# Node parts of the first three steps made from loaded nodes, in a gated graph network's prologue

**Profiler page.** One profiled execution on the slowest core, in us unless ns is written; L12 is line 12 of the kernel. 1 busy time (PEld: TensorE's weight loads), 2 busy tenths in 40 slices (PEclk: granted clock), 3 DMA queues, 4 the chain that ended last, 5 costly groups with the idle time before them and its releaser, 6 DMA issues.

```text
span 396.5 us, 6851 instructions
## 1 busy us (share of the span) xinstructions
PE 366.2 (92%) x2173; PEld 187.9 (47%) x2173; DVE 344.4 (87%) x646; ACT 286.0 (72%) x489; POOL 240.8 (61%) x262
## 2 busy tenths in 40 slices
PE   3599999999999999999999999999998999999930
PEld 2255555554455555555555545545544444555510
DVE  7778778999987779989998978998999999787795
ACT  2577677767888687777787888768877667867742
POOL 1455445556476447574674757559877677875452
PEclk9999999999999999999999999999999999999985
DMA  9764446544465465545432333222443344545004
GB/s 245 149 132 109 107 110 130 134 108 107 110 131 133 108 124 128 123 107 121 81 66 55 57 75 57 55 53 55 87 82 82 83 87 94 100 109 104 0 0 133
DMA packets 119251, 38.95 MB, mean 98 GB/s; under 512 B 85680, under 2 KB 119088, under 8 KB 119216
## 3 DMA queue, kind: packets, MB, share of 16 engines
q1 hardware_dynamic: 119216, 38.52, 45.4%
HBM read 13.34 MB, written 4.19 MB: 44 GB/s over the span
## 4 chain that ended last, share of the span: by engine, by line
PE 67%; DVE 21%; issue 6%; ACT 3%; DMA 1%; DVEq 0%; SPq 0%; ACTq 0%
PE P_r L310 6%; PE P_r L311 6%; PE P_z L312 6%; PE P_r L312 6%; PE P_z L311 6%; PE P_z L310 6%; DVE t_sb L536 4%; PE P_hn L310 3%; PE P_agg L322 3%; PE P_agg L324 3%; PE P_hn L311 3%; PE P_hn L312 3%; PE P_in L312 3%; PE P_in L310 3%; PE P_in L311 3%
## 5 line engine op out<-in xcount | busy, mean ns | idle before, releaser
L760 POOL TENSOR_TENSOR e_sb<-z_sb,hT 128x512 f32<-128x512 f32 x80 | 101.6, 1270 | 107.4 <-ACT z_sb L418 107.3
L765 POOL TENSOR_TENSOR h_parts<-hT,h_parts 128x512 f16<-128x512 f32 x80 | 93.4, 1167 | 35.0 <-ACT h_parts L448 34.7
L418 ACT ACTIVATE z_sb<-P_z,bias_rz,scale 128x512 f32<-128x512 f32 x80 | 62.3, 779 | 57.7 <-PE P_z L312 57.1
L536 DVE SCALAR_TENSOR_TENSOR t_sb<-P_hn,scale,r_sb 128x512 f32<-128x512 f32 x80 | 59.8, 747 | 28.6 <-ACT r_sb L427 28.0
L432 ACT ACTIVATE P_in<-P_in,columns_sb,scale 128x512 f32<-128x512 f32 x80 | 59.7, 746 | 24.9 <-DVE P_in L542 24.7
L521 DVE SCALAR_TENSOR_TENSOR P_in<-z_sb,P_in 128x512 f32<-128x512 f32 x80 | 55.3, 691 | 12.5 <-ACT P_in L432 12.3
L427 ACT ACTIVATE r_sb<-P_r,bias_rz,scale 128x512 f32<-128x512 f32 x80 | 62.3, 779 | 4.2 <-PE P_r L312 3.4
L528 DVE SCALAR_TENSOR_TENSOR hT<-P_in,scale,e_sb 128x512 f32<-128x512 f32 x80 | 59.2, 740 | 0.1
L547 DVE TENSOR_TENSOR g_lo<-P_agg,g_hi 128x512 f16<-128x512 f32 x80 | 54.3, 679 | 1.6 <-ACT g_hi L439 1.6
L542 DVE TENSOR_TENSOR P_in<-P_in,t_sb 128x512 f32<-128x512 f32 x80 | 55.0, 687 | 0.1
L448 ACT CAST h_parts<-hT 128x512 f16<-128x512 f32 x80 | 48.8, 610 | 0.1
(11 more groups left out here) (108 smaller groups left out, 720.4 us busy)
## 6 DMA issues: line engine op xcount, KB each, us to landing
hT<-in_xT SPq DMA_DIRECT2D x16, 256.0 KB, 3.1
adj_sb<-in_adj SPq DMA_DIRECT2D x16, 256.0 KB, 3.9
nodes<-in_x SPq DMA_DIRECT2D x16, 256.0 KB, 3.1
out_h<-nodes SPq DMA_DIRECT2D x16, 256.0 KB, 2.5
h_nodes<-h_parts SPq DMA_TRANSPOSE x80, 3.1
w_sb<-in_w_T SPq DMA_DIRECT2D x1, 384.0 KB, 3.4
wT_sb<-in_weightT SPq DMA_DIRECT2D x1, 320.0 KB, 4.3
columns_sb<-in_columns SPq DMA_DIRECT2D x1, 35.0 KB, 4.4
```

What stands on the lines that cost most here:

```text
L418: nc.scalar.activation(z_sb[step % 2][:, :], P_z[:, :], ACT.Sigmoid, bias=column(bias_rz, 1), scale=scale_col(step, OUT)).then_inc(s_zsig, 1)
L536: nc.vector.scalar_tensor_tensor(out=t_sb[step % 2][:, :], in0=P_hn[:, :], scalar=scale_col(step, BHN), in1=r_sb[step % 2][:, :], op0=ALU. ...
L760: nc.gpsimd.tensor_tensor(e_sb[step % 2][:, :], z_sb[step % 2][:, :], hT[TILE[step]][:, :], ALU.mult).then_inc(s_e, 1)
L765: nc.gpsimd.tensor_tensor(lo(h_parts[buf(step)]), hT[TILE[step]][:, :], hi(h_parts[buf(step)]), ALU.subtract).then_inc(s_hlo, 1)
```

**Timings so far.**

| what | before |
|---|---|
| time, median of 3 | 399.52 us |
| profiled execution, its time | 398.28 us |
| its span | 396.5 us |
| TensorE (PE) busy | 366.2 us, 92% |
| VectorE (DVE) busy | 344.4 us, 87% |
| ScalarE (ACT) busy | 286.0 us, 72% |
| GpSimd (POOL) busy | 240.8 us, 61% |
| TensorE in 20 to 40 us | 20.00 of 20 us |
| TensorE in 10 to 15 us | 1.65 of 5 us |
| VectorE in 10 to 15 us | 4.17 of 5 us |

**Reference program.**

```python
A = (adj != 0).astype(x.dtype)
h = x
for l in range(5):
    m = jnp.einsum('bnd,de->bne', h, weight[l])
    agg = jnp.einsum('bij,bid->bjd', A, m)
    gi = agg @ w_ih.T + b_ih
    gh = h @ w_hh.T + b_hh
    r = jax.nn.sigmoid(i_r + h_r)      # i_*, h_*: thirds of gi, gh
    z = jax.nn.sigmoid(i_z + h_z)
    n = jnp.tanh(i_n + r * h_n)
    h = (1.0 - z) * n + z * h
y = x + h * mask[..., None]
out = (y - mean(y)) / sqrt(var(y) + 1e-5)
```

**Patch.** For steps 0, 1 and 2 the kernel no longer transposes the scaled state by DMA. It loads `x` with nodes on the partitions (`nodes`, which the residual needed later anyway) before the first steps, scales it, and splits it: tiles 0 and 1 on ScalarE and GpSimd, tile 2 on VectorE. The scales of tiles 2, 3 and 4 come in batches of one tile, partly inside steps 0 and 1. The loads are put in another order. Six transposes whose result is not used stand ahead of the first aggregate. In steps 0 to 2 the next step's aggregate stands after the n products. The start and the high part of tiles 2, 3 and 4 move into steps 1 and 2, and the first transposing DMA is that of step 3. The folds of weights shift by some steps.

```diff
 
+    DIRECT = 3
+    IDLE_TURNS = 6
+
     def buf(step):
...
     BUF_BEFORE = [max((p for p in range(s) if buf(p) == buf(s)), default=None) for s in range(STEPS)]
-    BUF_USES = [sum(buf(p) == buf(s) for p in range(s + 1)) for s in range(STEPS)]
+    BUF_USES = [sum(buf(p) == buf(s) for p in range(DIRECT, s + 1)) for s in range(STEPS)]
 
...
 
-    BATCHES = [(0, 1), (1, 2), (2, 5), (5, 8), (8, 11), (11, 14), (14, 16)]
+    BATCHES = [(0, 1), (1, 2), (2, 3), (3, 4), (4, 5), (5, 8), (8, 11), (11, 14), (14, 16)]
     BATCH_OF = [b for b, (t0, t1) in enumerate(BATCHES) for _ in range(t0, t1)]
     LARGEST = {8: 5, 9: 6, 10: 7, 11: 8, 14: 9, 15: 10, 27: 11, 28: 12, 29: 13, 31: 14, 32: 15}
-    SPREAD = {11: 3, 16: 4, 34: 5, 39: 6}
-    PEAKS = {12: 3, 17: 4, 36: 5, 41: 6}
-    EXPS = {12: 3, 17: 4, 36: 5, 41: 6}
-    SIGMAS = {13: 3, 18: 4, 37: 5, 42: 6}
-    PRODUCTS = {15: 3, 20: 4, 39: 5, 44: 6}
+    SPREAD = {11: 5, 16: 6, 34: 7, 39: 8}
+    PEAKS = {12: 5, 17: 6, 36: 7, 41: 8}
+    EXPS = {12: 5, 17: 6, 36: 7, 41: 8}
+    SIGMAS = {13: 5, 18: 6, 37: 7, 42: 8}
+    PRODUCTS = {15: 5, 20: 6, 39: 7, 44: 8}
     START = {17: 5, 18: 6, 19: 7, 21: 8, 22: 9, 23: 10, 40: 11, 41: 12, 45: 13, 46: 14, 50: 15}
-    ADJACENCY = {0: 2, 1: 3, 2: 4, 13: 5, 14: 6, 15: 7, 16: 8, 18: 9, 19: 10, 31: 11, 32: 12, 33: 13, 34: 14, 37: 15}
-    FOLD = {2: 2, 4: 3, 6: 4}
-    FOLD_HIGH = {3: 2, 5: 3, 7: 4}
-    FOLD_LOW = {4: 2, 6: 3, 8: 4}
+    ADJACENCY = {13: 5, 14: 6, 15: 7, 16: 8, 18: 9, 19: 10, 31: 11, 32: 12, 33: 13, 34: 14, 37: 15}
+    FOLD = {4: 2, 6: 3, 8: 4}
+    FOLD_HIGH = {2: 1, 5: 2, 7: 3, 9: 4}
+    FOLD_LOW = {3: 1, 6: 2, 8: 3, 10: 4}
 
...
     LOAD_ADJ = {6: 5, 7: 6, 8: 7, 9: 8, 10: 9, 11: 10, 22: 11, 23: 12, 24: 13, 25: 14, 26: 15}
-    LOAD_NODES = {12: 0, 13: 1, 14: 2, 15: 3, 16: 4, 27: 5, 28: 6, 29: 7, 30: 8, 31: 9, 32: 10,
+    LOAD_NODES = {12: 3, 13: 4, 27: 5, 28: 6, 29: 7, 30: 8, 31: 9, 32: 10,
                   33: 11, 34: 12, 35: 13, 36: 14, 37: 15}
...
             load_x(1)
+            load_adjacency(0)
+            load_nodes(0)
             sp.dma_start(columns_sb[:, :], columns).then_inc(s_columns, 16)
-            load_adjacency(0)
+            load_nodes(1)
+            load_adjacency(1)
             load_x(2)
             load_x(3)
-            load_adjacency(1)
+            load_nodes(2)
+            load_adjacency(2)
             load_x(4)
-            for t in range(2, LANES):
-                load_adjacency(t)
-            for step in range(SPLIT):
-                to_nodes(step)
+            load_adjacency(3)
+            load_adjacency(4)
             for s in range(END):
-                if s + SPLIT < STEPS:
+                if 1 <= s < STEPS - SPLIT:
+                    if s == 1:
+                        to_nodes(DIRECT)
                     to_nodes(s + SPLIT)
...
                 t, b = TILE[step], buf(step)
-                pe.wait_ge(s_node[b], 16 * BUF_USES[step])
+                if step < DIRECT:
+                    pe.wait_ge(s_nlo, min(step + 1, 2))
+                    if step == 2:
+                        pe.wait_ge(s_nlo_dve, 1)
+                else:
+                    pe.wait_ge(s_node[b], 16 * BUF_USES[step])
                 if LAYER[step] == 0:
...
                 if rank == 0:
-                    pe.wait_ge(s_peaks, 5)
+                    pe.wait_ge(s_peaks, 7)
                 elif rank in (12, 14):
...
                 else:
-                    pe.wait_ge(s_peaks, min(7, 5 + (rank > 1) + (rank > 2)))
+                    pe.wait_ge(s_peaks, min(9, 7 + (rank > 1) + (rank > 2)))
                     pe.wait_ge(s_unscaled, {13: 12, 15: 13}.get(rank, rank))
...
 
-            def spread(bank, batch):
+            def spread(bank, batch, first=0):
                 t0, t1 = BATCHES[batch]
...
                 for i, t in enumerate(range(t0, t1)):
-                    mm = nc.tensor.transpose(graph(bank, i), column(peak, t).to_broadcast([128, 128]), ident[:, :])
+                    mm = nc.tensor.transpose(graph(bank, first + i), column(peak, t).to_broadcast([128, 128]), ident[:, :])
                 mm.then_inc(s_spread, 1)
...
                 three_pass(P_r, gate(u_hi[l], GR), gate(u_lo[l], GR), *g, False, True).then_inc(s_r, 1)
-                if s + 1 < STEPS:
+                if s == 1:
+                    spread(P_T, 3, 3)
+                if DIRECT <= s < STEPS - 1:
                     aggregate(s + 1)
...
                 three_pass(P_z, gate(whh_hi, GZ), gate(whh_lo, GZ), *h, True, False)
+                if s == 0:
+                    spread(P_T, 2, 3)
                 if s >= 2:
...
                 three_pass(P_in[s % 2], gate(u_hi[l], GN), gate(u_lo[l], GN), *g, True, True).then_inc(s_in, 1)
+                if s < DIRECT:
+                    aggregate(s + 1)
+                if s == 1:
+                    pe.wait_ge(s_peaks, 4)
+                    spread(P_T, 4, 3)
                 three_pass(P_z, gate(u_hi[l], GZ), gate(u_lo[l], GZ), *g, False, True).then_inc(s_z, 1)
...
                 if s in SPREAD:
-                    if SPREAD[s] == 3:
+                    if SPREAD[s] == 5:
                         pe.wait_ge(s_ulo, LAYERS)
...
             fold(P_in[1], 0)
+            spread(P_z, 1)
             fold(P_T, 1)
-            spread(P_z, 1)
-            pe.wait_ge(s_peaks, 2)
-            spread(P_z, 2)
+
+            for _ in range(IDLE_TURNS):
+                nc.tensor.transpose(graph(P_T, 3), ident[:, :], ident[:, :])
             aggregate(0)
...
             pe.wait_ge(s_wpeaks, 1)
-            pe.wait_ge(s_peaks, 3)
+            pe.wait_ge(s_peaks, 2)
             for s in range(STEPS):
...
 
+            def node_parts(t):
+                act.wait_ge(s_nodes[t], 16)
+                act.wait_ge(s_sigmas, BATCH_OF[t] + 1)
+                nc.scalar.activation(plain[t][:, :], nodes[t][:, :], ACT.Copy, scale=scale[:, t, SIG:SIG + 1]).then_inc(s_scaled, 1)
+                act.wait_ge(s_scaled, t + 1)
+                nc.scalar.copy(hi(h_nodes[t]), plain[t][:, :]).then_inc(s_nhi, 1)
+
             def fold_high(bank, l):
+                if l == 1:
+                    act.wait_ge(s_peaks, 5)
                 act.wait_ge(s_fold, l + 1)
...
                 act.wait_ge(s_T, rank + 1)
+                act.wait_ge(s_nlo, 2)
                 if rank >= 2:
...
             state_high(0)
+            node_parts(0)
             act.wait_ge(s_omega, 1)
...
             fold_high(P_in[1], 0)
+            aggregate_high(0)
+            node_parts(1)
             scaled_start(1)
             state_high(1)
-            scaled_start(2)
-            state_high(2)
-            aggregate_high(0)
-            fold_high(P_T, 1)
-            scaled_start(3)
-            scaled_start(4)
             act.wait_ge(s_bias, 1)
...
                     n_gate(s - 1)
-                if s + SPLIT < STEPS:
+                if 1 <= s < DIRECT:
+                    scaled_start(s + 1)
+                    state_high(s + 1)
+                if s == DIRECT - 1:
+                    scaled_start(DIRECT + 1)
+                    state_high(DIRECT + 1)
+                if DIRECT - 1 <= s < STEPS - SPLIT:
                     state_high(s + SPLIT)
...
 
+            def node_parts(t):
+                dve.wait_ge(s_nodes[t], 16)
+                nc.vector.tensor_scalar(hi(h_nodes[t]), nodes[t][:, :], scale[:, t, SIG:SIG + 1], None,
+                                        ALU.mult).then_inc(s_nhi_dve, 1)
+                dve.wait_ge(s_nhi_dve, 1)
+                nc.vector.scalar_tensor_tensor(out=lo(h_nodes[t]), in0=nodes[t][:, :], scalar=scale[:, t, SIG:SIG + 1],
+                                               in1=hi(h_nodes[t]), op0=ALU.mult, op1=ALU.subtract).then_inc(s_nlo_dve, 1)
+
             def largest(t):
...
 
-            def peaks_of(bank, batch):
+            def peaks_of(bank, batch, first=0):
                 t0, t1 = BATCHES[batch]
                 dve.wait_ge(s_spread, batch + 1)
-                nc.vector.tensor_reduce(peaks[:, t0:t1], bank[:, 0:(t1 - t0) * 128].rearrange("p (c k) -> p c k", c=t1 - t0),
+                nc.vector.tensor_reduce(peaks[:, t0:t1], bank[:, first * 128:(first + t1 - t0) * 128].rearrange(
+                                            "p (c k) -> p c k", c=t1 - t0),
                                         AX.X, ALU.max).then_inc(s_peaks, 1)
...
             largest(1)
+            adjacency(0)
             dve.wait_ge(s_wspread, 1)
...
             sigmas(1)
-            for t in range(2, LANES):
-                largest(t)
             dve.wait_ge(s_whh_hi, 1)
...
             fold_low(P_in[1], 0)
-            adjacency(0)
-            peaks_of(P_z, 2)
+            aggregate_low(0)
+            largest(2)
+            adjacency(1)
+            peaks_of(P_T, 2, 3)
             exponents(2)
             sigmas(2)
-            adjacency(1)
-            aggregate_low(0)
-            fold_low(P_T, 1)
+            largest(3)
```

(33 more changed lines are left out.)

**Outcome.** Run time went up by 1.1%.

With the change the kernel takes 403.62 us (403.49 to 404.16, 4 runs) against 399.19 us for the kernel before beside it. The ratio is 1.0112, 95% interval 1.0093 to 1.0131: 1.1% slower. The profiled execution took 403.49 us, its span is 400.9 us, 4.4 us longer than before.

The account below looks back on a forecast made before the run. Taking TensorE as the bound, it put step 3's first aggregate product at 32.8 us against 33.09, minus 0.3 us; weighing a possible 1.7 us for slow matmuls gave plus 0.7 us: 400.2 us, range 396.8 to 403.0.

Parts of the forecast that it names:

- the kernel is bound by TensorE: From 19.29 us TensorE works almost without a gap, so whatever the prologue gains or loses is carried whole to the end.
- the early part gains 3.4 us or more: Before step 0's hidden products: without the transposing DMA and scale wait they start near 13.3 us, not 16.68.
- the aggregate of step 3 comes at 30.4 us, after a wait of 4.7: Inside step 2: VectorE until 24.2 us, then tanh to DMA landing; TensorE, free near 25.7 us, waits 4.7 us.
- the slow rate: Matmuls behind the long wait at 0.43 us each instead of 0.22; if it returns, some 1.7 us on top.
- The mark: First aggregate product of step 3 on TensorE, used to compare both kernels: 32.8 us forecast against 33.09, minus 0.3 us.
- The way named for a faster end: VectorE through steps 0 and 1 about 2.5 us sooner, wait about 2 us, fast rate: 396.8 us; chance of faster 0.28.

**Why the forecast of no change missed: the wait that it named was there, ended later, and more came behind it.**

**Main cause.** The kernel is 1.1% slower (403.62 us against 399.19) because TensorE stands 4.93 us, from 26.8 to 31.8 us, in front of the aggregate of step 3, and then works at half clock until 36.3 us. It waits for a transposing DMA whose input, tile 3's scaled start, ScalarE makes only behind the tanh of step 1. With the scaling, cast and subtraction of tile 3 moved ahead of that tanh and nothing else changed, the kernel took 399.67 us, 1.001 of the kernel before. With the wait taken away by letting that aggregate read tile 2's node parts, which were there already, it took 399.81 us, ratio 1.0005. By these ratios both runs give back the 1.1%. At a like clock a little of it is left: of the kernel before's 31 executions beside them, 16 had a mean granted clock of 0.972 to 0.974 and a median of 399.88 us, the other 15 had 0.979 to 0.985 and a median of 398.89 us, while every execution of these two runs had 0.980 to 0.985. Against the second group they are 0.8 and 0.9 us behind, and in the traces, all of that higher clock, their last z gate is 0.9 us behind.

**That the kernel is bound by TensorE, so that the prologue counts in full: right behind step 3.** From there the distance between the two kernels stays all but the same, 4.02 us at step 10 and 4.42 at the last.

**That the early part gains 3.4 us or more: right.** The hidden products of step 0 came 3.65 us earlier, and its z gate 4.84 us, since the matmuls there were at the fast rate (0.22 us each from about 13.4 us) where they had been at 0.43 us from 16.7 to 19.2. The profile gives the granted clock there as 1.00 in both kernels, so what made them slow before isn't shown.

**That the aggregate of step 3 comes at 30.4 us, after a wait of 4.7: right in kind, 1.4 us early.** The sum for the tanh of step 1 ended on VectorE at 24.98 us and not at 24.2: VectorE began the reset of step 0 at 17.24 us where 17.0 was counted, and its two node products took 1.7 us, not 1.3. From there tanh, scaling, cast, subtraction and DMA took 6.8 us, not 6.15: in the chain the DMA alone is 3.41 us where 3.1 was counted. That the length of the wait, 4.93 us, came out near the 4.7 is luck: TensorE too was free 1.1 us later than the 25.7 us counted, after two waits for VectorE of 0.5 and 0.6 us in step 1.

**That the slow rate costs 1.7 us if it comes back: undersized, and weighed as a chance.** Some 1.0 us of it went into the sum. With 44 transposes in the wait and all else as in the change the kernel took 400.71 us (ratio 1.0033 where the change has 1.0112), and the z gate of step 3 came 2.2 us earlier: that is the price of the half clock. The granted clock was 1.00 up to the wait, 0.52 from 32 to 36.3 us, 1.00 after. The Trainium skill describes this pattern, a wait for a DMA after which the next piece of work starts throttled, in "TensorE: Matmul & The Clock Gate", section "HAM oscillation — how this bites in real kernels"; the trace agrees, with 4.93 us of wait and 0.43 us a matmul behind it.

**The mark: wrong by one fold.** The forecast compared the first aggregate product of step 3 in both kernels, 32.8 against 33.09 us. The kernel before had one fold of weights (0.65 us) behind it there which the changed one has still to do, in step 8. That term was left out: 0.65 us.

Together: +0.7 forecast, +1.4 for the landing, +1.2 for the clock, +0.65 for the fold and 0.33 us lost at step 70 (in all changed kernels; its cause wasn't followed) make 4.3 of the 4.4 us by which the span grew. So the mechanism was right and the step that failed is its sum: the landing was put 1.4 us too early, the slow rate was counted at 1.0 us where it cost 2.2, and the fold was counted at nothing.

**The way named for a faster end, VectorE through steps 0 and 1 sooner, so that the wait shrinks to about 2 us and the fast rate holds (396.8 us): not tried as such.** A short wait and the fast rate are not enough: with tile 3's start early TensorE waited 1.62 us for that DMA, the clock stayed at 1.00, and the kernel took 399.67 us. With no DMA waited for in steps 3 and 4 besides, it took 399.13 us, ratio 1.0002 (0.9984 to 1.002), though its z gate of step 0 was 4.5 us ahead. TensorE waited 0.5 and 0.6 us in step 1 for VectorE's mask and largest value, and 2.1 us at step 3 for the r gate of step 2, which ScalarE does behind the scaling of tile 4's start, which waited for VectorE's scale of tile 4. In the kernel before the largest values and scales of tiles 2 to 4 are done by 16.5 us, before the first hidden products; the change puts them where VectorE is busy 2.93 of 3 us. That this is what keeps the rest of the lead is read from the trace; no run made VectorE sooner, and a kernel with the new node parts and the old batch of scales was not tried.

**What to carry to other kernels.**

An earlier start is worth what is left of it at the first place where the old route takes over, here the first tile that still goes through the DMA: follow that tile's inputs back through each engine's order. On an engine that works in order, put what feeds a DMA ahead of instructions that wait for the loop, as moving three instructions was worth 4 us here; and if a wait of several microseconds stays on TensorE, count the half clock behind it too (2.2 us behind 4.9 here), or fill it. When two kernels are compared at a mark, compare what each has yet to do.

**What the runs showed of the hardware.**

A wait needn't be one long gap to cost the clock: with the aggregate of step 3 behind the hidden products, the longest wait was 2.18 us, with six matmuls behind it, and in the profiled execution the clock still fell in the middle of these. Other executions of the same kernel kept a mean granted clock of 0.982 against its 0.973, and took down to 400.18 us against 402.74. With waits of 1.62 and 0.82 us, in the kernel with tile 3's start early, the clock stayed at 1.00 from 20 to 50 us; and it stayed at 1.00 with a wait of 2.12 us, in the kernel that waited for no DMA in steps 3 and 4 besides. So the length of the longest wait alone didn't decide it.
